# Retention's first turns prepared beside the experts

### What does this kernel compute?

```python
# block 0, second half: mixture of 16 experts, 2 chosen per token
h = _layernorm(x) * (1 + cb) + sb
x = x + gb * _L0_ffn_ref(h, ...)          # out = sum over 2 chosen experts of weight * (silu(h@g) * (h@u)) @ d
# block 1, first half: retention with 8 heads
mod = (_silu(L1_c) @ L1_wmod).reshape(2, 6, 1, -1)
sa, ca, ga, sb, cb, gb = (mod[:, i] for i in range(6))
h = _layernorm(x) * (1 + ca) + sa
x = x + ga * _L1_attn_ref(h, ...)         # rmsnorm, q k v g projections, rope, retention, gated norm, output projection
# block 1, second half: x = x + gb * quantized gated MLP(...)
```

### What does the change do?

- Which pages a turn needs: a token of an early turn sits in an early page, since pages are filled by groups of turns. `pages_by(t)` gives the number of the first pages that hold all rows of turn t (23 for turns 0 and 1, 31 for turns 2 and 3). A gather now waits for these pages alone and reads from that part of the buffer.
- VectorE, ScalarE, SyncE and TensorE call retention's functions between tiles of the page loop: constants at tile 20, memsets from tile 20 on, the combining, moments and scaling of turns 0 and 1 at tiles 34 to 46, the squares at 44, the turning of turn 0's features at 47.
- For turns 0 to 2 the gating and the adding to x move from VectorE to GpSimd (for turn 2 also the weighting, to ScalarE and GpSimd).
- The late modulation is repeated in eight parts of 256 columns, each beside a page's turned rows in the unused half of its bank, at tiles 5, 9, ..., 33.
- The split of the weights starts at tile 2 instead of 12.
- Several of retention's buffers move onto a space of their own (`room`) that the gated MLP's buffers share later.

```diff
-    SPLIT_AT = [12 + 2 * n for n in range(len(W_PARTS))]
+    SPLIT_AT = [2 + 2 * n for n in range(len(W_PARTS))]
+    LATE_AT = [5 + 4 * n for n in range(4 * B)]
...
             for c in range(KC):
                 last = nc.tensor.transpose(EX(i)[:, c * P:(c + 1) * P], ...)
+            if i in LATE_AT:
+                n = LATE_AT.index(i)
+                which, b, _ = late_row(n)
+                last = nc.tensor.matmul(EX(i)[:, D:2 * D], m["pick"][0:B, b, :], m["rows"][1][0:B, which, :], start=True, stop=True)
             last.then_inc(e_xT.sem, 1)
...
-        repeat_shifts(1)
-        repeat_gates(1)
-    passed = Handover(e_y, e_y.now(NT - 1), wide_copied, y_stored)
+            between(pe, k)
+    def pages_by(t): return (2 * B * P * (LAST[group(t)] + 1) - E) // P + E
+    passed = Handover(e_y, e_down, late_kept, y_stored, scattered, pages_by)
...
+    CONSTANTS_AT, ZERO_AT, SQUARES_AT = 20, 20, 44
+    EARLY = ((34, 0, 0), (35, 1, 0), (37, 0, 1), (38, 1, 1), (39, 2, 0), (40, 3, 0), (42, 4, 0), (45, 2, 1), (46, 3, 1))
...
     # GpSimd, ahead of the turns
-        for s, stored in enumerate(passed.stored):
-            pool.wait_ge(stored, 16 * len(range(s, NT, len(passed.stored))))
-        gather(0)
+        all_stored(pool, passed.pages_by(0))
+        gather(0)
+        gather(1)
+        add_joined(0)
+        all_stored(pool, passed.pages_by(2))
+        gather(2, [0, 1])
+        layer_norm(0)
+        add_joined(1)
+        gather(2, [2, 3])
+        rms_norm(0)
+        layer_norm(1)
...
+        pool.wait_ge(added.sem, added.now(0))
+        gather(3, [0, 1])
         for s in slots:
             rotated(0, s)
...
     # VectorE, called with the tile's number from the page loop
+            for at, part, t in EARLY:
+                if k == at:
+                    (weigh_first, weigh_second, moments_of_x, scaled, modulated)[part](t)
...
     # TensorE, after the page loop
-        pe.wait_ge(passed.wide_copied, 4 * B)
-        features(0, 0)
-        pe.wait_ge(f_lo.sem, f_lo.now(0, 0))
-        inward(0, 0, 0)
-        features(0, 1)
-        for which in (2, 1):
-            inward(0, 0, which)
-        pe.wait_ge(f_lo.sem, f_lo.now(0, 1))
-        for which in (0, 2, 1):
-            inward(0, 1, which)
+        if k is not None:
+            if k == NT:
+                for s in slots:
+                    features(0, s)
+            return
+        for s in slots:
+            pe.wait_ge(f_lo.sem, f_lo.now(0, s))
+            inward(0, s, 0)
+        for s, which in ((0, 2), (1, 2), (0, 1), (1, 1)):
+            inward(0, s, which)
```

More of the change, by code:

```diff
@@ L147, in pair_slots @@
             self[name] = [[self.tile(f"{name}{s}_{x}", shape, F32R) for x in ("hi", "lo")] for s in range(n)]
-Handover = namedtuple("Handover", "results last_result wide_copied stored")
+Handover = namedtuple("Handover", "results products late_kept stored scattered pages_by")
 def flat(ap):
@@ L236, in build @@
         keep.pair("w_mlp_down", [HC, D])
+        keep.add("room", [4 * KC * 2 * B * P])
         keep.add("r2", [B, J, D])
@@ L242, in _ @@
                 def _(sp):
-                    first[0](sp)
+                    first[0](sp, second[0])
                     second[0](sp)
@@ L252, in _ @@
                 def _(v):
-                    first[2](v)
+                    first[2](v, second[2])
                     second[2](v)
@@ L257, in _ @@
                 def _(act):
-                    first[3](act)
+                    first[3](act, second[3])
                     second[3](act)
@@ L262, in _ @@
                 def _(pe):
-                    first[4](pe)
+                    first[4](pe, second[4])
                     second[4](pe)
@@ L373, in opening @@
     x_loaded = [sem(f"x_loaded{t}") for t in range(H2)]
+    late_kept = sem("late_rows_kept")
     rows_done, rows_copied, rows_ready, cols_done, cols_copied, wide_done, wide_copied = (sem(n) for n in (
@@ L409, in opening, with late_row @@
     wide_to = [flat(keep["gate_row0"][:, b]) for b in range(B)] + [flat(keep["mlp_shift_scale"][:, b]) for b in range(B)]
-    wide_to += [flat(keep["shift_scale"][:, b]) for b in range(B)] + [flat(keep["gate_row1"][:, b]) for b in range(B)]
+    def late_row(n):
+        half, b = n % 2, n // 2 % B
+        if n < 2 * B:
+            return SHIFTS[1] + half, b, keep["shift_scale"][:, b, half, :]
+        return GATES[1][half], b, keep["gate_row1"][:, b, half, :]
     def EX(i): return bank[i % 2]
@@ L417, in opening, with sync @@
     n_loaded = 2 * KC * (J // 2) + len(down_parts)
-    def sync(sp):
+    def sync(sp, between):
         sp.dma_start(m["c_col"][:], a["c"]).then_inc(c_in, 16)
@@ L455, in sync @@
             sp.dma_start(m["xin"][i % AHEAD][:], slot_in[i * P:(i + 1) * P, :]).then_inc(x_in[i % AHEAD], 16)
+            between(sp, i)
             if i - AHEAD - 4 >= 0:
@@ L508, in gpsimd, with vector @@
             scatter(t)
-    def vector(v):
+    def vector(v, between):
         step = Steps(v, Signal(v_steps, 0))
@@ L776, in vector, with scalar @@
                 split_low(SPLIT_AT.index(k - 1))
-    def scalar(act):
+            between(v, k)
+    def scalar(act, between):
         def copy_rows(l):
@@ L873, in expert_features @@
             nc.scalar.copy(flat(m["e_f"][i % 2][:]), EX(i)[:, 0:D]).then_inc(e_f.sem, 1)
+            if i in LATE_AT:
+                nc.scalar.copy(late_row(LATE_AT.index(i))[2], EX(i)[:, D:2 * D]).then_inc(late_kept, 1)
         def expert_silu(i):
@@ L901, in scalar, with tensor @@
                 split_high(SPLIT_AT.index(k))
-        keep_wide(range(2 * B, 4 * B))
-    def tensor(pe):
+            between(act, k)
+    def tensor(pe, between):
         def mod_columns(l):
@@ L920, in mod_rows, with repeat_gates, repeat_shifts @@
                 last.then_inc(rows_done, 1)
-        def repeat_gates(l):
-            pe.wait_ge(rows_ready, l + 1)
+        def repeat_gates():
+            pe.wait_ge(rows_ready, 1)
             pe.wait_ge(picked, 1)
             for b in range(B):
-                for n, which in enumerate(GATES[l]):
-                    last = nc.tensor.matmul(wide_bank(5 * l + b + l)[:, n * D:(n + 1) * D], m["pick"][0:B, b, :], m["rows"][l][0:B, which, :],
+                for n, which in enumerate(GATES[0]):
+                    last = nc.tensor.matmul(wide_bank(b)[:, n * D:(n + 1) * D], m["pick"][0:B, b, :], m["rows"][0][0:B, which, :],
                                             start=True, stop=True)
                 last.then_inc(wide_done, 1)
-        def repeat_shifts(l):
-            pe.wait_ge(rows_ready, l + 1)
+        def repeat_shifts():
+            pe.wait_ge(rows_ready, 1)
             pe.wait_ge(picked, 1)
             for b in range(B):
-                if l == 0:
-                    pe.wait_ge(wide_copied, b + 1)
-                nc.tensor.matmul(wide_bank(2 * l + B + b)[:], m["pick"][0:B, b, :], flat(m["rows"][l][0:B, SHIFTS[l]:SHIFTS[l] + 2, :]),
+                pe.wait_ge(wide_copied, b + 1)
+                nc.tensor.matmul(wide_bank(B + b)[:], m["pick"][0:B, b, :], flat(m["rows"][0][0:B, SHIFTS[0]:SHIFTS[0] + 2, :]),
                                  start=True, stop=True).then_inc(wide_done, 1)
@@ L1046, in tensor @@
             if k == 1:
-                repeat_gates(0)
+                repeat_gates()
             if k == 2:
-                repeat_shifts(0)
+                repeat_shifts()
             if 0 <= k - 3 < J:
@@ L1073, in turn_rows @@
                 pe.wait_ge(e_f.sem, e_f.now(i - 2))
+            if i - 2 in LATE_AT:
+                pe.wait_ge(late_kept, LATE_AT.index(i - 2) + 1)
             for c in range(KC):
                 last = nc.tensor.transpose(EX(i)[:, c * P:(c + 1) * P], m["xin"][i % AHEAD][:, c * P:(c + 1) * P], keep["ident"][:])
+            if i in LATE_AT:
+                n = LATE_AT.index(i)
+                if n == 0:
+                    pe.wait_ge(rows_ready, 2)
+                which, b, _ = late_row(n)
+                last = nc.tensor.matmul(EX(i)[:, D:2 * D], m["pick"][0:B, b, :], m["rows"][1][0:B, which, :], start=True, stop=True)
             last.then_inc(e_xT.sem, 1)
@@ L1124, with __init__ @@
     PIECES = HC + 2
-    def __init__(self, nc, sem, m, a, name, which, w_in, w_down, codes):
+    def __init__(self, nc, sem, m, a, name, which, w_in, w_down, codes, raws=None):
         self.nc, self.codes, self.w_in, self.w_down = nc, codes, w_in, w_down
         self.src, self.src_down = a["w_" + which], a[f"w_{which}_down"]
-        self.raws = [m.add(f"{name}_raw{n}", [HC * P], I32 if codes else F32) for n in range(2)]
+        self.raws = raws or [m.add(f"{name}_raw{n}", [HC * P], I32 if codes else F32) for n in range(2)]
         self.scaled_out = m.add(f"{name}_full", [HC * P]) if codes else None
@@ L1218, in gated_mlp @@
     mod_col = keep["mod_col1"]
-    m.add("xn", [2 * B, D])
-    m.add("feat", [KC, N])
-    m.pair_slots(["f"], [KC, N], 2)
+    m.over("room", "xn", [2 * B, D])
```

(149 more changed lines are left out.)

15 lines of the change are left out of this document (4 added, 11 removed).

### Where does the old version spend its time?

One profiled execution on the slowest core, in us unless ns is written; L12 is line 12 of the kernel. 1 busy time (PEld: TensorE's weight loads), 2 busy tenths in 40 slices (PEclk: granted clock), 3 DMA queues, 4 the chain that ended last, 5 costly groups with the idle time before them and its releaser, 6 DMA issues. The chain is left out here.

```text
span 660.3 us, 10093 instructions
## 1 busy us (share of the span) xinstructions
PE 567.3 (86%) x3362; PEld 480.6 (73%) x3362; DVE 394.5 (60%) x1124; ACT 261.7 (40%) x602; POOL 275.3 (42%) x330
## 2 busy tenths in 40 slices
PE   2887785477999846999999999956999999999996
PEld 2476674346899634888888888845888888888885
DVE  4725777753344447788778878532564676764632
ACT  1353322013677513455454535422445424323331
POOL 2211244660000156688898675221343443443432
PEclk9987887556999957999999999976999999999998
DMA  8969400224666323032112202002101110000010
GB/s 260 233 201 313 148 33 32 79 95 128 184 186 187 121 84 99 22 80 81 34 48 72 45 12 55 1 0 40 17 17 26 21 24 1 1 32 1 33 33 32
DMA packets 81234, 51.39 MB, mean 78 GB/s; under 512 B 52384, under 2 KB 77216, under 8 KB 81056
## 3 DMA queue, kind: packets, MB, share of 16 engines
q1 hardware_dynamic: 76496, 41.59, 23.0%
q0 software_dynamic: 3072, 8.39, 3.9%
q10 hardware_dynamic: 1616, 0.78, 0.5%
HBM read 32.12 MB, written 18.61 MB: 77 GB/s over the span
## 5 line engine op out<-in xcount | busy, mean ns | idle before, releaser
L1296 POOL TENSOR_TENSOR mlp_h_lo<-mlp_hid,mlp_h_hi 128x512 fp32r<-128x512 f32 (+1 forms) x48 | 63.9, 1331 | 129.1 <-ACT mlp_h_hi L1463 129.1
L1605 POOL DMA_INDIRECT ret_y<-slot_out,slot x32 | 33.6, 1050 | 86.0 <-DMA slot_out<-front_yout 78.0
L1463 ACT CAST mlp_h_hi<-mlp_hid 128x512 fp32r<-128x512 f32 (+1 forms) x48 | 29.8, 620 | 45.6 <-DVE mlp_hid L1369 25.3
L1371 DVE SCALAR_TENSOR_TENSOR mlp_hid<-bank,mlp_s_in,mlp_sil 128x512 f32<-128x512 f32 (+1 forms) x24 | 18.0, 752 | 42.4 <-ACT mlp_sil L1455 42.4
L1081 PE MATMUL bank<-w_exp,front_e_f 128*128 x188 | 40.7, 341 | 0.1
L1369 DVE TENSOR_TENSOR mlp_hid<-mlp_sil,bank 128x512 f32<-128x512 f32 (+1 forms) x24 | 16.5, 687 | 40.3 <-ACT mlp_sil L1455 40.3
L109 PE MATMUL bank<-w_qkvg_hi,ret_f_hi 128*128 128x512 f32 x96 | 39.4, 410 | 0.9 <-DVE ret_f_lo L1746 0.9
L109 PE MATMUL bank<-mlp_f_hi,w_mlp_hi 128*128 128x512 f32 x88 | 36.3, 413 | 2.8 <-DVE mlp_f_lo L1345 2.8
L109 PE MATMUL bank<-w_qkvg_lo,ret_f_hi 128*128 128x512 f32 x96 | 38.2, 398 | 0.0
L109 PE MATMUL bank<-w_qkvg_hi,ret_f_lo 128*128 128x512 f32 x96 | 38.2, 398 | 0.0
L761 DVE TENSOR_TENSOR front_e_hid<-front_e_silu,bank 128x96 f32<-128x96 f32 x47 | 11.9, 254 | 43.0 <-ACT front_e_silu L879 43.0
(11 more groups left out here) (284 smaller groups left out, 1707.2 us busy)
## 6 DMA issues: line engine op xcount, KB each, us to landing
slot_in<-front_zeros SPq DMA_DIRECT2D x1, 6016.0 KB, 20.8
front_xin<-slot_in SPq DMA_DIRECT2D x47, 128.0 KB, 2.2
slot_out<-front_yout SPq DMA_DIRECT2D x47, 128.0 KB, 1.9
ret_rope<-in_rope SPq DMA_DIRECT2D x8, 512.0 KB
x<-in_x SPq DMA_DIRECT2D x8, 256.0 KB, 8.1
out<-x SPq DMA_DIRECT2D x8, 256.0 KB, 2.3
w_exp<-in_w_gate SPq DMA_DIRECT2D x8, 192.0 KB, 4.0
w_exp<-in_w_up SPq DMA_DIRECT2D x8, 192.0 KB, 4.0
```

Of the source, the lines that this page charges most:

```text
L1296: nc.gpsimd.tensor_tensor(m["h"][1][part, j, :], m["hid"][g % 2][part, :], f32(m["h"][0][part, j, :]), ALU.subtract).then_inc(h_lo.sem, 1)
L1371: nc.vector.scalar_tensor_tensor(hid, up, m["s_in"][part, 1, j:j + 1], sil, ALU.mult, ALU.mult).then_inc(prod.sem, 1)
L1463: nc.scalar.copy(m["h"][0][hidden(j), j, :], m["hid"][g % 2][hidden(j), :]).then_inc(h_hi.sem, 1)
L1605: nc.gpsimd.indirect_dma_start(y_of(t)[:, k, b, :], None, slot_out, bass.IndirectOffsetOnAxis(ap=keep["slot"][:, k, t, b:b + 1], axis=0)). ...
```

### How long did it take before?

| what | value |
|---|---|
| time, median of 3 runs | 660.35 us (659.71 to 663.25) |
| the profiled execution's own time | 662.06 us |
| its span | 660.3 us |
| TensorE busy in the span | 567.3 us (86%) |
| VectorE, ScalarE, GpSimd busy | 394.5, 261.7, 275.3 us |
| TensorE's mean granted clock | 0.906 of full |

### Faster or slower?

The edit saved 2.9% of the run time.

The changed kernel takes 642.07 us (median of 4 runs, 638.86 to 642.59) beside 660.03 us before, a ratio of 0.9707 with a 95% interval of 0.9663 to 0.9751: 18 us, 2.9% faster. The profiled executions have spans of 640.5 and 660.3 us; the one before took 662.06 us, 2.0 us above its median, so the spans differ by 19.8 us where the medians differ by 18.0.

The account below looks back on a forecast made before the run. It took the kernel as bound first by TensorE, then by a serial handover. Scores starting near 240.5 instead of 259.75 us save 19 us; 660.35 - 19.5 is about 640.8; predicted 640.5 us, range 635.5 to 647.

Parts of the forecast that it names:

- The handover: Between page loop and first scores: projection starts near 230.5 us, rotation hides under it, scores near 240.5: 19 us less.
- The projection at the full clock: Retention's first projection: 36 products, one every 0.23 us at the full clock, 8.3 us, ending near 239.
- The loop's growth: Page loop: eight late modulation pieces of 256 columns add about 4.0 us on a busy TensorE, ending near 229.2 us.
- the split of the features and 1 us of stalls: Behind the loop's end near 229.2 us: with these, stalls behind inserted VectorE work, the projection starts near 230.5.
- Turn 0's remainder: Inside turn 0: VectorE's combining of turn 2 leaves, GpSimd gets turn 2's joining and half a gather; counted as even.
- The way to a slower kernel: Page loop: gathers compete with page loads, last 20 tiles take 2.6 us instead of 1.4, about 665 us; slower 0.04.

Follow-up runs that it names:

- the longer filling: The kernel before, with 72 and 36 idle turnings of the identity put into TensorE's two waits, results never read: 664.13 us, ratio 1.0059 to the kernel before.

### Why was the prediction right?

The main cause of the gain is shown by undoing it: with the preparation of turns 0 and 1 put back behind the page loop, and all else of the change kept, the kernel took 666.6 us in place of 642.1, more than the 661.2 of the kernel before timed beside it. Between the loop and the first scores TensorE had stood still for 10.5 us (turn 0's features) and 5.3 us (rotation); in the changed kernel these two waits are gone. The kernel with the preparation put back pays more than the 18 us of the gain, 24.5 us, since GpSimd there issues turn 1's gathers before it gates turn 0 and two half gathers before the rotation; how much of the excess comes of that was not measured.

- **The handover would leave the path.** It did. The prediction had the projection start right behind the loop and the rotation hide under it. Measured: the projection starts at 233.87 us, with the last page's product just issued at 233.53, and the rotation is turned at 242.25 us with no wait. With turn 1's preparation alone put back ahead of the rotation the kernel took 646.4 us, 4.4 us more than the changed one; turn 0's preparation and turn 1's gathers put back too cost another 20 us. Turn 0 was not put back by itself.
- **The projection at the full clock.** Predicted 8.3 us, measured 8.4 (233.87 to 242.25). The kept clock alone gains nothing while the waits stand: with idle products in both waits of the kernel before, the projection ran at the full clock in 8.6 us instead of 11.1, and the kernel took 664.1 us beside 659.6, for the rotation came 17.8 us behind turn 0's features as against 17.9. In the changed kernel the rotation's turning follows on the projection, so there its 2.7 us count; no run parts them from the waits.
- **The loop's growth was mis-sized.** The step priced eight late modulation products of 256 columns at half of a 512-column one each, "about 4.0 us", and added 1.3 us for "the split of the features and 1 us of stalls". The loop grew by 7.8 us. A tile with a late product lasts 0.81 us longer, 6.5 us for eight, not 4.0. With each such product issued twice a tile grew by only a further 0.44 us: the predicted price, 0.5 us, was that of a product in a row of its like. One that breaks the loop's run costs 0.37 us on top of the 0.44, so eight cost 6.5. The other 1.3 us are what was forecast for the rest: 0.8 us lie behind the last page's turning, where turn 0's features are turned as well (0.60 us), the remainder in single tiles. The preparation cost the loop 1.8 us at most: it was 77.4 us long with the preparation taken out and 79.2 with it in.
- **Turn 0's remainder was counted as even; it gave 3 us.** The prediction set VectorE's relief from combining turn 2 against GpSimd's added joining and half gather. From the first scores to turn 1's projection the kernel needs 9.3 us instead of 12.4. GpSimd's added joining and gathers held up nothing there, and VectorE's masking of the scores begins at 244.59 us, 0.9 us after the scores start; before, it began 3.9 us after them, behind the combining of turn 2. With the scores at the lower clock but that combining moved, the stretch took 10.0 and 11.2 us; with the scores at the full clock but the combining still on VectorE, 14.7 us, the clock having fallen again behind the scores. So the combining gave 1.2 to 2.4 of the 3.1 us, and the clock at most the rest.
- **The sum.** Two errors cancel: scores were forecast at 240.5 us and came at 243.71, 3.2 us late (1.1 us of it from before the loop), and the next stretch gave 3.1 us back. The path was foreseen; that the total came out as close as it did is luck in part. The time of 642.07 us lies 1.6 us above the forecast of 640.5, inside the range of 635.5 to 647 and within the kernel's own scatter of 638.9 to 642.6.
- **The way to a slower kernel** did not open. It would have had gathers inside the loop hold up VectorE and with it the tiles; but the gathers start at 202.38 us among the pages' loads, VectorE first uses turn 0's rows at 213.28 us without a wait, and no tile of the loop's second half without a late product lasts longer than 1.6 us; the 2.6 us of the prediction was its author's estimate.

### What carries over to other kernels?

When a phase ends with a chain that hops from engine to engine, ask which of its inputs were there long before the phase ended; here 23 of 47 pages held all that the next phase's first two turns needed, and moving that work under a loop bound by another engine cost the loop under 2 us and took some 16 us of standstill out. Price an operation that is slipped into a tight loop by what it does to the loop's period, not by its duration among its like: here 0.81 us instead of the 0.5 that it took in a row of its like. And a low clock beside a wait is not yet a cost: make the engine fast at that place and see whether what comes next was waiting for it; here the rotation was not.

### What did the runs show of the hardware?

- TensorE's granted clock fell while the engine was still counted as busy: in the kernel with the longer filling it was at full from 225 to 228 us and 0.73 on average from 228 to 229.5, with TensorE busy for 1.40 of 1.50 us, at the end of the run of late products that contract over two rows only. In the changed kernel, where these products stand singly between the loop's, the clock is 1.00 through the loop's end and the handover (224 to 253 us). Why it fell there, no run shows.
- A gather was not done when its bar on GpSimd ended: with the preparation behind the loop, turn 0's fourth gather ends on GpSimd at 235.87 us (234.92 + 0.95), and VectorE's wait for the rows (10.42 us, ended by the DMA into them) ends at 237.67, 1.8 us later.
